# Graph convolution stage: statistics combined before the message's low half, and the power split in two

**Profile.** The page is one execution under the profiler, slowest core; times in us unless marked ns, Lnnn a source line. Parts: engine busy times, 40 slices in busy tenths (PEclk is TensorE's granted clock), DMA queues, the critical chain, the costliest instruction groups (busy, mean ns, idle before and its releaser), DMA issues. The chain is left out here.

```text
span 1456.7 us, 26831 instructions
## 1 busy us (share of the span) xinstructions
PE 1374.7 (94%) x8557; PEld 1200.5 (82%) x8557; DVE 1079.1 (74%) x2599; ACT 929.4 (64%) x1666; POOL 721.8 (50%) x679
## 2 busy tenths in 40 slices
PE   8999978999999999999999999996799999999995
PEld 7888867888888888888888888885788888888883
DVE  4888875777777777777777777776577777777774
ACT  4666645676767676767676767674356566665653
POOL 3111115666696666876667866667233333222233
PEclk9999998999999999999999999998899999999998
DMA  3111101000010000000000100000001111111101
GB/s 93 44 43 43 43 15 59 1 0 0 0 52 9 0 0 0 35 23 0 0 0 14 43 0 0 0 0 22 30 16 44 44 43 43 43 43 43 42 22 30
DMA packets 46202, 35.81 MB, mean 25 GB/s; under 512 B 3154, under 2 KB 37844, under 8 KB 46164
## 3 DMA queue, kind: packets, MB, share of 16 engines
q1 hardware_dynamic: 45732, 35.14, 7.4%
q10 hardware_dynamic: 432, 0.20, 0.1%
HBM read 10.16 MB, written 8.39 MB: 13 GB/s over the span
## 5 line engine op out<-in xcount | busy, mean ns | idle before, releaser
L532 POOL TENSOR_TENSOR rh_lo<-rh,rh_hi 128x512 fp32r<-128x512 f32 x160 | 207.0, 1294 | 230.6 <-ACT rh_hi L653 222.6
L834 POOL TENSOR_TENSOR c_rstd<-c_var_eps,c_minus_half 128x12 f32<-128x12 f32 x37 | 84.2, 2277 | 273.6 <-DVE c_var_eps L1068 273.6
L538 POOL TENSOR_TENSOR h_lo<-h,h_hi 128x512 fp32r<-128x512 f32 x160 | 207.7, 1298 | 12.8
L667 DVE TENSOR_TENSOR psum<-psum,h 128x512 f32<-128x512 f32 x160 | 111.9, 699 | 104.8 <-ACT psum L657 104.8
L653 ACT CAST rh_hi<-rh 128x512 fp32r<-128x512 f32 x160 | 99.5, 622 | 121.1 <-DVE rh L685 121.1
L650 ACT ACTIVATE psum<-psum,bias_cols 128x512 f32<-128x512 f32 x160 | 106.0, 662 | 107.7 <-PE psum L604 107.7
L586 PE MATMUL psum<-adj_t_hi,hn_hi 128*128 128x256 f32 x640 | 172.7, 303 | 0.6 <-DVE m_lo L679 0.6
L685 DVE TENSOR_TENSOR rh<-psum,h 128x512 f32<-128x512 f32 x160 | 110.6, 691 | 71.7 <-ACT psum L650 71.5
L588 PE MATMUL psum<-adj_t_hi,hn_lo 128*128 128x256 f32 x640 | 159.5, 283 | 0.0
L586 PEld LDWEIGHTS psum<-adj_t_hi,hn_hi 128*128 128x128 f32 x640 | 122.3, 191 | 1.0 <-issue 1.0
L588 PEld LDWEIGHTS psum<-adj_t_hi,hn_lo 128*128 128x128 f32 x640 | 122.6, 192 | 0.0
(11 more groups left out here) (170 smaller groups left out, 4077.6 us busy)
## 6 DMA issues: line engine op xcount, KB each, us to landing
x_in<-in_x_dram SPq DMA_DIRECT2D x32, 256.0 KB, 2.8
h<-state SPq DMA_DIRECT2D x32, 256.0 KB, 2.3
y1t<-state SPq DMA_DIRECT2D x32, 256.0 KB, 2.4
out_dram<-res SPq DMA_DIRECT2D x32, 256.0 KB, 2.3
conv_in<-in_L_gnn_weight_dram SPq DMA_DIRECT2D x1, 448.0 KB, 4.9
w_in<-in_L_gnn_w_w_dram SPq DMA_DIRECT2D x3, 128.0 KB, 4.1
adj_n<-in_adj_dram SPq DMA_DIRECT2D x1, 256.0 KB, 4.0
u_in<-in_L_gnn_u_w_dram SPq DMA_DIRECT2D x2, 64.0 KB, 3.5
```

The costliest lines, as they stand in the source:

```text
L532: pool.tensor_tensor(rh_lo[:, q, :], rh[:, q, :], rh_hi[:, q, :].bitcast(F32), ALU.subtract).then_inc(rh_lo_done, 1)
L538: pool.tensor_tensor(h_lo[:, q, :], h[:, (g - 1) % G, :], h_hi[:, q, :].bitcast(F32), ALU.subtract).then_inc(h_lo_done, 1)
L667: dve.tensor_tensor(cb, cb, hg, ALU.subtract).then_inc(dif_done, 1)
```

**Starting point.**

| | before |
|---|---|
| median of three runs | 1455.65 us (1453.53 to 1456.33) |
| the profiled execution's own time | 1458.58 us |
| its span | 1456.7 us |
| TensorE busy over the span | 1374.7 us (94%) |
| VectorE busy | 1079.1 us (74%) |
| ScalarE busy | 929.4 us (64%) |
| GpSimd busy | 721.8 us (50%) |
| 1200 to 1300 us, inside the convolution stage: TensorE, VectorE, ScalarE, GpSimd busy | 93.16, 75.36, 61.20, 29.25 us |
| granted TensorE clock in that stretch | 1.00 |

**Reference program.**

```python
# layer 2: Chebyshev convolution with the adjacency; both stacks use the same adj
x = _layernorm(x + _L2_gnn_ref(x, adj, adj, L2_gnn_weight_1))
# y = x @ W0 + adj @ x @ W1 + adj^2 @ x @ W2 + adj^3 @ x @ W3

# layer 3: message passing
features = relu(H @ psi_w + psi_b)
messages = einsum('nm,bnd->bmd', coeff * A, features)
h = relu(concatenate((messages, H)) @ phi1_w + phi1_b)
x = _layernorm(x + h @ phi2_w + phi2_b)

def _layernorm(x, eps=1e-5):
    return (x - mean(x)) / sqrt(var(x) + eps)
```

**Modification.** VectorE combines the statistics ahead of the subtraction `msg_lo`, which now stands between the combination and the low half of the third power of the convolution. GpSimd raises the 12 variances to the power -0.5 in two operations, one of 4 columns and one of 8. The columns are renumbered so that x3's four are the last of the twelve; they are raised first, and VectorE waits for them alone. `shift`, which ScalarE needs, waits for both.

```diff
-    LN0, LN1, LN2 = 0, 1, 2
+    LN0, LN2, LN1 = 0, 1, 2
@@ GpSimd
                 pool.wait_ge(var_done, s + 1)
-                pool.tensor_tensor(rstd[:, p, :], var_eps[:, p, :], minus_half[:, :], ALU.pow).then_inc(rstd_done, 1)
-                pool.wait_ge(rstd_done, s + 1)
+                early, late = slice(LN1 * TILES, BATCH), slice(0, LN1 * TILES)
+                pool.tensor_tensor(rstd[:, p, early], var_eps[:, p, early], minus_half[:, early], ALU.pow).then_inc(rstd_done, 1)
+                pool.tensor_tensor(rstd[:, p, late], var_eps[:, p, late], minus_half[:, late], ALU.pow).then_inc(rstd_done, 1)
+                pool.wait_ge(rstd_done, 2 * s + 2)
                 pool.tensor_tensor(shift[:, p, :], negmean[:, p, :], rstd[:, p, :], ALU.mult).then_inc(shift_done, 1)
@@ VectorE
                 if live(it, u, L_W):
                     inner_lo(w, 1)
-                if live(it, u, L_F):
-                    dve.wait_ge(msg_hi_done, m + 1)
-                    dve.tensor_tensor(msg_lo[:, :], psum[:, B_M, :], msg_hi[:, :].bitcast(F32),
-                                      ALU.subtract).then_inc(msg_lo_done, 1)
                 dve.wait_ge(bn_done[LN0], upto(s + 1))
...
                 dve.tensor_tensor(var_eps[:, p, :], parts[:, 1, :], parts[:, 2, :], ALU.add).then_inc(var_done, 1)
+                if live(it, u, L_F):
+                    dve.wait_ge(msg_hi_done, m + 1)
+                    dve.tensor_tensor(msg_lo[:, :], psum[:, B_M, :], msg_hi[:, :].bitcast(F32),
+                                      ALU.subtract).then_inc(msg_lo_done, 1)
                 if live(it, u, L_W):
                     inner_lo(w, 2)
                 if live(it, u, L_X3):
                     n = s - L_X3
-                    dve.wait_ge(rstd_done, s + 1)
+                    dve.wait_ge(rstd_done, 2 * s + 1)
```

**Effect.** Change in run time: -2.3%.

The changed kernel takes 1422.9 us (1422.50 to 1423.47, four runs) against 1455.99 us for the kernel before, four runs each. The ratio is 0.9772, 95% interval 0.9753 to 0.9791: 33 us less. The profiled execution took 1422.50 us, its span is 1420.6 us.

A forecast was written before the change was run, and what follows sets the result against it. TensorE, nearly full, was taken to be held in each convolution slot by one gap behind the power and x; 0.95 us for 32 slots, 30 us off 1455.65, gave 1425.5 us, range 1420 to 1438.

The forecast's parts named there:

- The bound and the chain: Convolution slot: TensorE nearly full, idle only before x3's transposes (1.04 us of weight loads), held by msg_lo, statistics, power, x, x2t_lo.
- The cap: Convolution slot: x3's power comes 2.1 us earlier, but x2t_lo then waits for x2t_hi, so transposes start only 1.04 us earlier.
- shift: GpSimd in a convolution slot: the added power of 8 columns ends near 1222.3, before the old 1222.76, so shift isn't later.
- The sum: Convolution stage: 0.95 us for each of 32 slots, 30 us, taken from 1455.65, gives about 1425.5 us.
- the partial slots: Convolution slots short of TensorE work: they may add 1 or 2 us of gain, with jitter taking about as much.
- The discount of 0.09 us for an exactly balanced chain: Full convolution slots: 0.95 us taken as the gain where the transposes could start 1.04 us earlier.
- The way to a slower kernel: Convolution stage: gapless TensorE granted a tenth less clock, costing 1.2 us a slot, about 1462 us; slower had chance 0.03.

**Why the prediction was right, and which terms were mis-sized.**

**The bound and the chain: right.** The prediction said that TensorE's one idle stretch in a slot of the convolution stage stood ahead of the transposes of x3, held by VectorE's x and x2t_lo behind GpSimd's power. That is the main cause of the result: the idle time there (0.87 us of matmul, 1.04 us of weight loads) is gone and a full slot fell from 12.59 to 11.53 us, and 28 such slots give 30.4 of the 36.1 us by which the two traces differ (the medians differ by 33.1 us). It was tested from both sides. With the new order alone the kernel took 32.6 us less than before, with the split power alone 31.7 us, with both 33.1 us. The parts don't add up (64 us) because either alone is about enough to fill the same gap. With both, but x3's columns raised last, only 19.4 us were gained, and the idle stretch was half back: 0.45 us of weight loads, in slots of 12.01 us.

**The cap: right.** By the prediction x3's power would be ready 2.1 us earlier, and only 1.04 us of that would count. It said that x would come right behind c_lo and that x2t_lo would then wait for ScalarE's x2t_hi. In the trace x starts at 1206.13 us, at the end of c_lo, and x2t_lo waits 0.41 us for x2t_hi; a full slot gained 1.07 us. The change brings x's power at about 1205.48, 0.65 us before VectorE can use it. A spare power of 1.0 us ahead of the two cost a full slot 0.12 us, so GpSimd no longer sets the pace.

**shift: right in full slots.** The operation on GpSimd that ScalarE's x2 needs was to come no later than before. In full slots it does not: x2 no longer waits for it, where it waited 0.38 us. What the prediction did not say is that here the new order pays for the split. With the split alone shift is late (x2 waits 0.74 us), the copy of x3's transpose behind x2 is late, and the slot is 0.08 us longer than with both.

**The sum: short by 3 us, and partly luck.** The prediction took 0.95 us for each of 32 full slots, 30 us, and nothing net for the partial slots; that is 1425.5 us, and 1422.9 us was measured.

- Full slots: in the traces 28 intervals at the full pace gave 30.4 us, 1.09 us each (1.07 us in the 26 settled ones). The 30 us came out because two errors cancelled: too little a slot, and too many slots. The discount of 0.09 us for an exactly balanced chain was not there: x2t_lo ends at 1208.34 us and the weights of the transposes load at 1208.45 us with no idle time.
- Filling: not a gain but a loss. The first three intervals went from 27.08 to 27.76 us, the first two by 0.35 us each. In those two shift and ScalarE's x2 stand in the chain of waits, and shift waits for both powers, which together take 0.35 us longer than the one did. With the new order alone the three intervals took 27.10 us, with the split alone 27.69 us, so the split costs it.
- Draining: a gain of 5.4 us, not 1 or 2. The two intervals behind the full ones gave 1.5 us, the last three 3.9 us. Before, the chain of waits passes through the power in each of slots 32 to 35 and in the last (1396.88, 1409.03, 1421.19, 1432.20 and 1449.69 us); after, from slot 32 on, only in the last (1413.29 us). With the power in the chain TensorE stood idle more, and before the change its granted clock fell from 1.00 to 0.50 in the second-last interval (1438 to 1441 us); after the change it stayed at 1.00 there, and the same matmuls took 3.5 us of the chain instead of 5.9. That is an estimated 2.4 of the 5.4 us, a term that the prediction did not have. Either half of the change alone drains as fast (47.7 and 47.4 us against 52.8 before and 47.4 with both).

**The way to a slower kernel: did not happen.** It was a lower clock for a TensorE without gaps. The granted clock is 1.00 in the convolution stage from 1100 to 1300 us with TensorE 100% busy, as it was at 93%; that is the 2.4 GHz level. By the Trainium skill, page "TensorE: Matmul & The Clock Gate", section "Part 1: The HAM clock gate (the "warmup" mystery)", it is activity that releases the throttle and idleness that brings it; the trace agrees as far as a filled gap did not lower the clock, and the clock fell in the draining slots before the change, after a stretch with TensorE busy for 1.16 of 3 us.

**What to carry to other kernels.**

When a steady loop is bound by one engine with one gap, a shortened chain counts only up to that gap, and the cap is what to price: two cures for the same gap are worth hardly more than one. Before a small operation is split so that the urgent part comes first, look at what waits for the second part; here it needed the earlier start to stay free of cost in a full slot, and while the pipeline filled it cost 0.35 us in each of the first two. Price the slots in which the pipeline fills and drains apart from the full ones, each by the chain that holds it: the same change lost 0.7 us in the first and gained 5.4 us in the last.

**What the runs showed of the hardware.**

A power on GpSimd of 4, 8 and 12 columns took 1016, 1636 and 2278 ns: about 155 to 160 ns a column and about 0.4 us for the instruction. Split in two, 4 and 8 columns, it took 0.35 us more: the second starts 0.99 us after the first and takes 1.64 us, against 2.28 us for the one.

The idle time shown for a matmul understates what a gap costs. It counts from the modelled end of the matmul before, for 128 columns 0.27 us after its start, while back to back the next starts 0.11 us after it. The gaps of 0.87 and 0.29 us stood for slots longer by 1.07 and 0.49 us than with the whole change, and a slot 0.14 us longer, with the new order alone, showed no gap at all. The idle time of the weight loads was the better measure: 1.04 and 0.45 us for the slots longer by 1.07 and 0.49 us.

Back to back, fp32r matmuls of 512 columns (L920, L921) started 0.23 us apart and those of 256 columns 0.12 us; the two records of the fp32 matmul of 512 columns (L918) took 0.43 us each. The Trainium skill, page "TensorE: Matmul & The Clock Gate", section "Wait — 56ns, not 53.3ns?", gives 215.7 ns for 512 columns at the full clock; the trace has a little more for fp32r, and it decides here.
